# Overlapping the last products of a ternary FFN with the quantisation of the next slice

**Profiler page.** One profiled execution on the slowest core, in us unless ns is written; L12 is line 12 of the kernel. 1 busy time (PEld: TensorE's weight loads), 2 busy tenths in 40 slices (PEclk: granted clock), 3 DMA queues, 4 the chain that ended last, 5 costly groups with the idle time before them and its releaser, 6 DMA issues.

```text
span 8896.5 us, 57563 instructions; the slowest of 8 cores (8869.0 to 8896.5 us)
## 1 busy us (share of the span) xinstructions
PE 3206.3 (36%) x12882; PEld 1314.3 (15%) x13138; DVE 4155.9 (47%) x4457; ACT 3611.0 (41%) x4378; POOL 44.1 (0%) x87
## 2 busy tenths in 40 slices
PE   2100102201598888889800000000640037000976
PEld 0000000000233333333300000000210013000422
DVE  4500175575544444444433566666236640666011
ACT  3544322222233333333355466666226641566011
POOL 1000000000000000000000000000000000000000
PEclk7555555555799999999955555555875568555987
DMA  7776301100222222222255111111641135111754
GB/s 170 262 247 191 127 1 38 38 10 26 76 93 93 100 95 95 95 100 90 85 201 201 60 40 40 38 41 39 163 123 39 39 107 168 51 39 40 212 173 145
DMA packets 372152, 887.86 MB, mean 100 GB/s; under 512 B 50016, under 2 KB 148320, under 8 KB 330848
## 3 DMA queue, kind: packets, MB, share of 16 engines
q1 hardware_dynamic: 276912, 704.78, 25.8%
q10 hardware_dynamic: 82944, 167.81, 5.0%
q0 software_dynamic: 11952, 11.57, 0.9%
HBM read 727.79 MB, written 167.77 MB: 101 GB/s over the span
## 4 chain that ended last, share of the span: by engine, by line
DVE 39%; ACT 22%; DMA 17%; PE 11%; issue 7%; DVEq 1%; ACTq 1%; SPq 1%; POOL 0%; POOLq 0%
DVE zt L80 13%; PE pout L1294 8%; DMA ub<-u_sp 5%; ACT wqt L80 4%; ACT wqs L80 4%; DMA wmean<-wgvt 4%; ACT mq L80 3%; DMA wmean<-woutT 3%; DVE res L80 3%; DVE paby L80 3%; DVE Mx L80 2%; ACT wabs L80 2%; DVE sg_t L80 2%; DVE u_r L80 2%; DVE gc_t L80 2%
## 5 line engine op out<-in xcount | busy, mean ns | idle before, releaser
L1294 PE MATMUL pout<-q_r,qo_r 128*128 128x512 bf16 x4012 | 910.7, 386 | 2667.0 <-ACT mq L80 2608.3
L80 ACT ACTIVATE mq<-zt,pbh 128x512 f32<-128x512 f32 x1792 | 1293.6, 722 | 280.3 <-DVE zt L80 22.6
L80 DVE SCALAR_TENSOR_TENSOR zt<-mq,zt 128x512 f32<-128x512 f32 x1792 | 1240.4, 692 | 325.5 <-DVE zt L80 219.8
L1016 PE MATMUL pvg<-q,qwv 128*128 128x512 bf16 x4014 | 1024.6, 410 | 384.3 <-DVE u_r L80 218.9
L1021 PE MATMUL pvg<-q,qwg 128*128 128x512 bf16 x4014 | 920.0, 379 | 4.3
L1294 PEld LDWEIGHTS pout<-q_r,qo_r 128*128 128x128 bf16 x4096 | 399.8, 99 | 3182.1 <-issue 2736.2
L80 ACT ACT_TABLE_LOAD x81 | 103.9, 1283 | 1709.4 <-PE pout L1294 426.5
L80 ACT ACTIVATE wabs<-wmean 128x2048 f32<-128x2048 f32 (+1 forms) x256 | 379.6, 1483 | 461.3 <-DMA wmean<-wgvt 257.6
L1016 PEld LDWEIGHTS pvg<-q,qwv 128*128 128x128 bf16 x4096 | 422.1, 104 | 957.3 <-issue 549.8
L80 DVE TENSOR_TENSOR o_ts<-o_ts,c2b 128x8192 f32<-128x8192 f32 x4 | 34.8, 8692 | 952.4 <-DMA lbuf<-ln_sp 952.4
L1021 PEld LDWEIGHTS pvg<-q,qwg 128*128 128x128 bf16 x4096 | 400.3, 98 | 483.7
(11 more groups left out here) (143 smaller groups left out, 3541.6 us busy)
## 6 DMA issues: line engine op xcount, KB each, us to landing
wmean<-wgvt SPq DMA_DIRECT2D x128, 1024.0 KB, 5.8
wld<-wgvt SPq DMA_DIRECT2D x128, 1024.0 KB, 4.9
qo_r<-qo_sp SPq DMA_DIRECT2D x512, 256.0 KB, 3.3
wmean<-woutT SPq DMA_DIRECT2D x128, 512.0 KB, 4.2
u_sp<-u_r ACTq DMA_DIRECT2D x64, 1024.0 KB, 3.9
wo_r<-woutT SPq DMA_DIRECT2D x128, 512.0 KB, 3.5
ub<-u_sp SPq DMA_DIRECT2D x256, 256.0 KB, 3.6
q_r<-q_sp SPq DMA_DIRECT2D x512, 128.0 KB, 4.0
```

The source lines that it names most:

```text
L80: r = f(*a, **kw)
L1016: t.matmul(pvg[:, 2 * q * TS:(2 * q + 1) * TS], qwv[:, r * 2048 + k * 128:r * 2048 + (k + 1) * 128], q1[:, (ts * DC + k) * TS:(ts * DC + k ...
L1294: last = t.matmul(pout[:, d * TS:(d + 1) * TS], qo_r[:, (i % 4) * 1024 + d * 128:(i % 4) * 1024 + (d + 1) * 128], q2_r[:, (i % 4) * TS:(i ...
```

**Old kernel.**

- time, median of 2 runs: 8908.23 us
- the profiled execution's own time: 8898.08 us
- its span (slowest core): 8896.5 us
- PE busy: 3206.3 us (36%)
- DVE busy: 4155.9 us (47%)
- ACT busy: 3611.0 us (41%)
- granted TensorE clock, mean: 0.671
- DMA: 887.86 MB, mean 100 GB/s

**Reference program.**

```python
def _act_quant(x):
    scale = QB / jnp.maximum(jnp.max(jnp.abs(x), axis=-1, keepdims=True), EPS)
    q = jnp.clip(jnp.round(x * scale), -QB - 1, QB) / scale
    return x + jax.lax.stop_gradient(q - x)
def _weight_quant(w):
    scale = 1.0 / jnp.maximum(jnp.mean(jnp.abs(w)), EPS)
    q = jnp.clip(jnp.round(w * scale), -1.0, 1.0) / scale
    return w + jax.lax.stop_gradient(q - w)
def _bitlinear(x, w):
    return jnp.einsum('bsd,od->bso', _act_quant(x), _weight_quant(w))
...
h = x * jax.lax.rsqrt(jnp.mean(x * x, axis=-1, keepdims=True) + EPS) * w_norm
gv = _bitlinear(h, w_gv)
value, gate = jnp.split(gv, 2, axis=-1)
u = value * jax.nn.silu(gate)
out = _bitlinear(u, w_out)
return residual + out
```

**Modification.** The quantisation works on units of two blocks (1024 columns an instruction), two units a round, 16 rounds a slice. The eighth level is replaced on VectorE by a comparison with -0.5 and a subtraction. u's loads move from the SyncE queue to the GpSimd queue. q2_sp and qo_sp are laid out in groups of four blocks; a slice's quantised blocks are loaded once and kept in SBUF for both halves, and weights come four blocks (1 MB) to a load, two buffers. The product of slice ts is emitted ahead of the quantisation of ts+1; its first half is evicted by VectorE in the middle of that quantisation, its second after it.

```diff
-    qo_sp = nc.dram_tensor("qo_sp", [2, HC, 128, 8 * 128], BF16, kind="Internal").ap()
-    q2_sp = nc.dram_tensor("q2_sp", [HC, 128, S], BF16, kind="Internal").ap()
+    qo_sp = nc.dram_tensor("qo_sp", [2, HC // 4, 128, 4 * 1024], BF16, kind="Internal").ap()
+    q2_sp = nc.dram_tensor("q2_sp", [NTS, HC // 4, 128, 4 * TS], BF16, kind="Internal").ap()
...
-    HYB_S = [-64.0, -32.0, -16.0, -8.0, -4.0, -2.0, -1.0, -0.5]
+    HYB_S = [-64.0, -32.0, -16.0, -8.0, -4.0, -2.0, -1.0]
...
-        @blk.sync
-        def _(s, ts=ts):
+        @blk.gpsimd
+        def _(g, ts=ts):
+            for u in range(HC // 2):
+                lane = u % 2
...
+                if ts > 0 or u >= 2:
+                    pu = (ts, u - 2) if u >= 2 else (ts - 1, u + HC // 2 - 2)
+                    g.wait_ge(sV.h, vfin[pu])
+                for half in range(2):
+                    tk = rUB.inc(u, g.dma_start(
+                        out=ub2[:, (2 * lane + half) * TS:(2 * lane + half + 1) * TS],
+                        in_=u_sp[2 * u + half, :, ts * TS:(ts + 1) * TS]))
+                ub2_toks[(ts, u)] = tk
 
         @VEC
         def _(v, ts=ts, vb=vb, ab=ab, sl=sl):
...
+            for p in range(NP):
+                if mid_cb is not None and p == NP // 2:
+                    mid_cb(v)
                 for lane in range(2):
+                    u = 2 * p + lane
+                    v.wait_ge(*ub2_toks[(ts, u)])
+                    ubv = ub2.ap()[:, lane * 2 * TS:(lane + 1) * 2 * TS] \
+                             .rearrange("p (c w) -> p c w", c=2)
+                    v.tensor_tensor(out=ubv, in0=ubv, in1=s2bc, op=ALU.mult)
+                for k in range(7):
                     for lane in range(2):
+                        c0, c1 = lane * 2 * TS, (lane + 1) * 2 * TS
+                        v.wait_ge(sA.h, ab + 16 * p + 2 * k + lane + 1)
                         v.scalar_tensor_tensor(
+                            out=zt2[:, c0:c1],
+                            in0=mq2[:, c0:c1], scalar=HYB_S[k],
+                            in1=(ub2 if k == 0 else zt2)[:, c0:c1],
                             op0=ALU.mult, op1=ALU.add)
+                for lane in range(2):
+                    c0, c1 = lane * 2 * TS, (lane + 1) * 2 * TS
+                    v.tensor_scalar(out=mq2[:, c0:c1], in0=zt2[:, c0:c1],
+                                    scalar1=-0.5, scalar2=1.0,
+                                    op0=ALU.is_ge, op1=ALU.mult)
+                    v.tensor_tensor(out=zt2[:, c0:c1], in0=zt2[:, c0:c1],
+                                    in1=mq2[:, c0:c1], op=ALU.subtract)
+                for lane in range(2):
+                    c0, c1 = lane * 2 * TS, (lane + 1) * 2 * TS
                     v.scalar_tensor_tensor(
+                        out=mq2[:, c0:c1], in0=zt2[:, c0:c1], scalar=-1.0,
+                        in1=ub2[:, c0:c1], op0=ALU.mult, op1=ALU.add)
...
+    def emit_f2_loads_mms(ts, dg1_gate):
...
+            for cj in range(HC // 4):
+                s.wait_ge(*st_tok[(ts, 2 * cj)])
+                s.wait_ge(*st_tok[(ts, 2 * cj + 1)])
+                if prev_f2_m0 is not None:
+                    s.wait_ge(sMM.h, prev_f2_m0 + HC + 4 * cj + 4)
+                q2tok[cj] = rQ2R.inc(cj, s.dma_start(
+                    out=q2_r[:, cj * 2048:(cj + 1) * 2048],
+                    in_=q2_sp[ts, cj]))
+            for c in range(2 * (HC // 4)):
+                dg, cj = divmod(c, HC // 4)
+                if c >= 2:
+                    s.wait_ge(sMM.h, f2_m0 + (c - 1) * 4)
+                elif prev_mm_end is not None:
+                    s.wait_ge(sMM.h, prev_mm_end)
+                f2_toks[c] = rF2.inc(c, s.dma_start(
+                    out=qo_r[:, (c % 2) * 4096:(c % 2 + 1) * 4096],
+                    in_=qo_sp[dg, cj]))
...
             for dg in range(2):
                 if dg == 1:
-                    t.wait_ge(sA.h, f2_a0 + 8)
+                    t.wait_ge(sV.h, dg1_gate)
...
+    def mk_evdg0(ts, f2_m0):
+        def cb(v):
+            v.wait_ge(sMM.h, f2_m0 + HC)
+            if ts > 0:
+                v.wait_ge(sOut.h, 16 * DC * ts)
+            for d in range(8):
+                v.tensor_copy(out=o_ts[:, d * TS:(d + 1) * TS],
+                              in_=pout[:, d * TS:(d + 1) * TS])
+        return cb
...
     emit_q2_slice(0)
     for ts in range(NTS):
+        dg1_gate = sV.n + (22 * NP // 2 + 8 if ts + 1 < NTS else 8)
+        f2_m0 = emit_f2_loads_mms(ts, dg1_gate)
         if ts + 1 < NTS:
-            emit_q2_slice(ts + 1)
-        emit_f2_slice(ts)
+            emit_q2_slice(ts + 1, mid_cb=mk_evdg0(ts, f2_m0))
+        else:
+            @VEC
+            def _(v, ts=ts, f2_m0=f2_m0, cb=mk_evdg0(ts, f2_m0)):
+                cb(v)
+        emit_f2_epilogue(ts, f2_m0)
```

More of the change, by code:

```diff
@@ L122, in build_program @@
     rUB = DRing(st, nc, "rUB", 2)
-    rF2 = DRing(st, nc, "rF2", 4)
+    rF2 = DRing(st, nc, "rF2", 2)
+    rQ2R = DRing(st, nc, "rQ2R", 16)
+    rQ2S = DRing(st, nc, "rQ2S", 2)
     rUSP = DRing(st, nc, "rUSP", 2)
@@ L127, in build_program @@
     rQoS = DRing(st, nc, "rQoS", 2)
-    rQ2S = DRing(st, nc, "rQ2S", 2)
     sOut = Sem(st, nc, "sOut")
@@ L1058, in _ @@
                 sc.wait_ge(sV.h, wo_v0 + ii + 1)
-                rQoS.inc(ii, sc.dma_start(out=qo_sp[dg, j],
-                                          in_=qo_t[:, (ii % 2) * 1024:(ii % 2 + 1) * 1024]))
+                rQoS.inc(ii, sc.dma_start(
+                    out=qo_sp[dg, j // 4, :, (j % 4) * 1024:(j % 4 + 1) * 1024],
+                    in_=qo_t[:, (ii % 2) * 1024:(ii % 2 + 1) * 1024]))
     tok_woq = sA.n
@@ L1146, in build_program @@
     f2b = f2.enter_context
-    qo_r = f2b(nc.sbuf_tensor("qo_r", [128, 4 * 1024], BF16))
-    q2_r = f2b(nc.sbuf_tensor("q2_r", [128, 4 * TS], BF16))
+    qo_r = f2b(nc.sbuf_tensor("qo_r", [128, 2 * 4096], BF16))
+    q2_r = f2b(nc.sbuf_tensor("q2_r", [128, (HC // 4) * 2048], BF16))
     o_ts = f2b(nc.sbuf_tensor("o_ts", [128, DC * TS], F32))
@@ L1153, in build_program @@
     rstd2b = f2b(nc.sbuf_tensor("rstd2b", [128, TS], F32))
[L1154 to L1157, removed]
+    ub2 = f2b(nc.sbuf_tensor("ub2", [128, 4 * TS], F32))
+    zt2 = f2b(nc.sbuf_tensor("zt2", [128, 4 * TS], F32))
+    mq2 = f2b(nc.sbuf_tensor("mq2", [128, 4 * TS], F32))
+    q2c = f2b(nc.sbuf_tensor("q2c", [128, 4 * TS], BF16))
     f2p = contextlib.ExitStack()
@@ L1170, in build_program, with emit_q2_slice, voff @@
     ub2_toks = {}
-    q2stash = {}
-    def emit_q2_slice(ts):
+    st_tok = {}
+    NP = HC // 4
+    def emit_q2_slice(ts, mid_cb=None):
         vb, ab = sV.n, sA.n
-        for jj in range(HC):
-            vfin[ts * HC + jj] = vb + 20 * (jj // 2) + 19 + (jj % 2)
+        def voff(p):
+            return 8 if (mid_cb is not None and p >= NP // 2) else 0
+        for u in range(HC // 2):
+            pp, lane = divmod(u, 2)
+            vfin[(ts, u)] = vb + 22 * pp + voff(pp) + 21 + lane
         sl = slice(ts * TS, (ts + 1) * TS)
-        @blk.sync
-        def _(s, ts=ts):
-            for jj in range(HC):
-                nj = ts * HC + jj
+        @blk.gpsimd
+        def _(g, ts=ts):
+            for u in range(HC // 2):
+                lane = u % 2
@@ L1183, in _ @@
                 if ts == 0:
-                    s.wait_ge(*TOK[("usp", jj)])
-                    if jj < 2:
+                    g.wait_ge(*TOK[("usp", 2 * u)])
+                    g.wait_ge(*TOK[("usp", 2 * u + 1)])
+                    if u < 2:
                         for h_, v_ in BND:
[L1187 to L1193, removed]
+                            g.wait_ge(h_, v_)
@@ L1195, in _ @@
+                if ts > 0 or u >= 2:
[6 more added lines that the diff above has]
+                ub2_toks[(ts, u)] = tk
         @VEC
         def _(v, ts=ts, vb=vb, ab=ab, sl=sl):
-            for pj in range(HC // 2):
-                for lane in range(2):
[L1199 to L1205, removed]
+            s2bc = s2b.ap()[:, sl].rearrange("p (c w) -> p c w", c=1) \
+                                  .broadcast_to((128, 2, TS))
@@ L1206, in _ @@
                     for lane in range(2):
-                        r = (2 * pj + lane) % 2
-                        v.wait_ge(sA.h, ab + 18 * pj + 2 * k + lane + 1)
+                        c0, c1 = lane * 2 * TS, (lane + 1) * 2 * TS
+                        v.wait_ge(sA.h, ab + 16 * p + 2 * k + lane + 1)
                         v.scalar_tensor_tensor(
-                            out=zt2[:, r * TS:(r + 1) * TS],
-                            in0=mq2[:, r * TS:(r + 1) * TS], scalar=HYB_S[k],
-                            in1=(ub2 if k == 0 else zt2)[:, r * TS:(r + 1) * TS],
+                            out=zt2[:, c0:c1],
+                            in0=mq2[:, c0:c1], scalar=HYB_S[k],
+                            in1=(ub2 if k == 0 else zt2)[:, c0:c1],
@@ L1213, in _ @@
                             op0=ALU.mult, op1=ALU.add)
                 for lane in range(2):
```

(84 more changed lines are left out.)

**Outcome.** Faster: a run takes 11.2% less time than it did.

The changed kernel takes 7930.28 us in the median of 11 runs (7920.43 to 7953.39), the kernel before 8935.52 us in its 10 runs; the ratio is 0.8884, 95% interval 0.886 to 0.8907. The profiled execution took 7942.0 us, its span is 7940.4 us. In it TensorE was granted 0.683 of its full clock on cores 0 to 3 and 0.693 on cores 4 to 7, whose median span is 27 us shorter (7904.1 against 7931.0).

What follows compares the result with a forecast made beforehand. The prediction took the phase to be bound by VectorE, ScalarE and TensorE taking turns. 5011 us before the phase, 2080 for rounds, 273 for epilogues with evictions and 333 for the end gave 7697; with contention 7740 us, range 7580 to 7980.

Steps and rivals of the forecast that it cites:

- 735 us: Products of slices 0 to 2, run under the next quantisation: about 245 us each leaves the path, 735 us.
- 520 us: Quantisation rounds on 1024-wide operations with 7 levels: sixty-four rounds take 2080 us, 520 less.
- a half product fits before the eviction in the middle: Overlapped product: 512 matmuls, about 130 us, fit into the 260 us before the mid eviction.
- 43 us for contention: Last phase: some contention between the 1 MB loads and u's reloads, raising the time from 7697 to 7740 us.
- strongest way to no gain: u's reloads on GpSimd's queue: at 28 us instead of 5, rounds give 1470 us back, about 9200 us; slower 0.03.
- 32.5 us for a round of four blocks: Quantisation round: seven levels 18.8, multiply 1.4, longer tail about 7, reload 5; 32.5 us against 40.6.
- 7 for the tail: End of a quantisation round: the longer tail adds about 7 us.
- 64 rounds: Quantisation of all four slices: sixty-four rounds take 2080 us.
- start of the phase: Kernel before the quantisation and product phase: 5011 us until it begins.
- three epilogues with evictions: Last phase: three epilogues of 79 us with 12 us of evictions each, 273 us.
- last product and epilogue: From the third epilogue's end to the span's end, with the last product exposed: 333 us.
- the 1.73 us of a narrow level: Quantisation level: 0.69 and 0.72 us busy plus 0.32 lost between engines; same loss gives 2.69 us a wide level.

**Why the prediction was right in the main and 190 us short.**

The prediction was 7740 us, in a range of 7580 to 7980; the changed kernel took 7930.3. It named two gains: 735 us because three products run under the next slice's quantisation, and 520 us because a round on instructions twice as wide is shorter. The first came nearly as forecast, the second to three fifths.

**The main cause: three products left the path.** Before, VectorE and ScalarE quantised a slice, then waited while TensorE multiplied; now the product of slice ts runs under the quantisation of ts+1. With that order alone undone, and wide operations, reload queue and 1 MB weight loads kept, the kernel took 8640.7 us in place of 7930.3. On core 5, where the phase begins at the same time in both profiled runs (within 4 us), VectorE waited 937 us for products in place of 217, and the span is 681 us longer. That core took 8895.7 us in the kernel before and 7902.6 in the changed one: of these 993 us the order carries 681 and all the rest together 312. The forecast of 735 us was three times 245; the runs show 720 us of waits removed. The prediction also argued that a half product fits before the eviction in the middle, and it does, done 154 us early.

**The order costs little in contention.** With the products underneath, VectorE waits longer for u's reloads, by 50, 34 and 29 us on cores 3, 5 and 6. The prediction added 43 us for contention (7697 raised to 7740) without working it out from anything, so that the size fits is luck. Its strongest way to no gain, that GpSimd's loads would land after 28 us each, did not come true: their median is 5.3 us. The kernel's first loads, from which it was taken, were some 80 issued in a row, of 32 to 512 KB; those here come two at a time. That this is why they landed late was not tried.

**The wide round was mis-sized, and that is the miss.** The prediction had 32.5 us for a round of four blocks against 40.6 before, 520 us less in all; its own terms (18.8 for the levels, 1.4 for the multiply, 7 for the tail, 5 for the reload) add up to 32.2. In the trace 64 rounds fill 2293 us (from the first multiply at 5056 to VectorE's last operation on slice 3 at 7539, less two epilogues of 85 us and three evictions of 6.4 us), 35.8 us each, so the wide rounds gave about 305 us where 520 were forecast. This is read from the two traces; no run put the narrow rounds back. Ledger of the span, predicted and measured:

| term | predicted | measured |
|---|---|---|
| start of the phase | 5011 | 5056 |
| 64 rounds | 2080 | 2293 |
| three epilogues with evictions | 273 | 274 |
| last product and epilogue | 333 | 317 |
| sum | 7697 | 7940 |

In a round of slice 0, which took 35.1 us, the parts went thus. From the start of the multiply to the first operation of the levels it was 3.1 us against 1.4: ScalarE's first sign stands between them on VectorE's chain, and the prediction had only the multiply there. The fourteen operations of the levels took 19.4 us against 18.8. The tail and the reload together took 12.6 us (5.6 to the end of the first unit, 7.0 from there to its next multiply) against 12. On average over all rounds 0.7 us more came on top, about the 0.5 to 0.8 us a round by which the reload waits were shorter when no product ran underneath.

The level was sized by the wrong chain. The prediction took the 1.73 us of a narrow level as VectorE's 0.69, ScalarE's 0.72 and 0.32 us of handover, and so had 1.23 + 1.15 + 0.32 for the wide one, 2.69. But 1.73 is also twice VectorE's 0.69 + 0.17, the gap that stands in the line of the trace from which it was read; in the narrow round the two sums coincide. In the wide round they do not: twice 1.225 + 0.17 is 2.79, which is what the trace has, and ScalarE has 0.25 us of idle time before a sign.

**The reload was the largest single item left.** A unit's buffer comes free only with the last operation of its round, so the whole way of the reload stands on VectorE's chain, 409 us in the rounds. With twice the buffers the kernel took 7563.7 us, 367 less by the medians and 337 by the ratios, and VectorE's wait for u fell from 435.2 to 27.7 us, 26.2 of it for the very first load. The queue is not the point: with the loads on ScalarE's queue they landed after 3.9 us in place of 5.3 and the kernel took 7897.1 us, its ratio to before (0.8875) within the interval of the changed kernel's.

**One part of the change works against it.** The comparison and the subtraction that replace the eighth level take VectorE 4.26 us a round, the level itself takes 2.79. The prediction priced that tail and did not compare it. With the eighth level back the kernel took 7813.9 us, 93 us less by the ratios and 116 by the medians; 64 times 1.47 is 94. The step saves ScalarE two signs a round, but it is VectorE that sets the pace of the levels: its fourteen operations run with 0.17 us between them, while ScalarE idles 0.25 us before nearly every sign. For the fp32 durations of this the Trainium skill, page "VectorE: DVE Perf Modes", section "The TRN2 errata — SBUF-src ops pay a fixed extra latency per instruction", gives (N+151)/0.96 ns for an fp32 tensor_tensor; at 1024 columns that is an estimate of 1224 ns, and the trace has 1225. The same page, "Mode 2×_2P — use both read ports for one tensor", says that an fp32 tensor_scalar on SBUF gets twice the rate, which an fp32 tensor_tensor does not. The comparison takes 694 ns here, the subtraction 1225: the trace agrees on which is faster, and the ratio of the whole durations is 1.77.

**The late start of the phase is mostly the clock of the stage ahead.** The phase began at 5056 us on the slowest core, 42 us later than in the profiled run of before (5014; the prediction wrote 5011). On cores 0 to 3 it began at 5051 to 5060 us, on cores 4 to 7 at 5019 to 5030, and in the kernel before at 4996 to 5024 on all eight. A stretch ahead of the phase in which TensorE is busiest, on core 3 and then on core 5 of the changed kernel's profiled run (start:end, length, busy us and instructions of PE, PEld, DVE, ACT and POOL, mean granted clock, DMA share, GB/s):

```profile
3000.00:4000.00 1000.00, 929.78 (x3859) 398.09 (x3857) 472.47 (x545) 392.90 (x362) 0.00 (x0) 0.90 0.26 95
3000.00:4000.00 1000.00, 891.11 (x3871) 388.79 (x3870) 471.99 (x541) 393.98 (x363) 0.00 (x0) 0.94 0.26 96
```

Core 3 was granted a mean clock of 0.90 there, core 5 0.94, as core 6 of the kernel before (0.94), and it took TensorE 929.8 us in place of 891.1 for about as many matmuls. So most of the 45 us in the ledger is no effect of the change. What lowered the clock on those cores is not shown.

**What stays open.** The overlap was not tried on the narrow rounds; its share is known only from taking it away.

**What to carry to other kernels.**

When two stages use different engines and the order of the programs alone keeps them apart, emit the later stage first and put its evictions where the other stage has reached its middle; check that half a product fits, with its time at hand. Price a two-lane chain as the larger of the serial chain of a lane and the sum of an engine's operations with their gaps, and ask of every replaced operation whether the engine that gets it is the one that sets the round. A buffer that comes free only at the end of a round puts the whole reload on the path: a second set of buffers was worth 337 to 367 us here, a queue with a shorter landing nothing measurable.

**What had not been expected.**

A second wait costs VectorE time even where it is already satisfied. Behind an operation of its own alone the next starts 0.10 us later: from 5254.86 to 5256.99 there are 2.13 us, 0.69 and 1.23 of them busy, and two gaps. Where the program also waits for ScalarE's signal, given 0.16 us before VectorE is free (a sign ends at 5236.42, VectorE's operation at 5236.58), the gap is 0.17 us. It is 0.17 us as well before the multiply in the run with two sets of buffers, whose load has had a round to land. Over the 896 wide operations of the levels the difference of 0.07 us is an estimate of 60 us. No run took the second wait out.

The landing of a 256 KB load was 1.4 us longer from GpSimd's queue (5.3 us) than from ScalarE's (3.9 us). The Trainium skill, page "DMA: Bandwidth & Descriptors", section "Specifications", gives about 1 us for the GpSimd path against 0.6 us for the sync and scalar path to the first byte, a difference of 0.4; the measured difference, to the landing, has the same sign and is larger. The section "Issuing engines are not separate DMA queues" says that starting DMAs on several engines at once saves only the time it takes to issue them; here the move to another engine changed the landing as well, and the total not measurably.
